# Two-layer graph kernel: node rows of nine edge groups drawn by masked products on TensorE instead of gathered, and the first edge product moved ahead in the step

## What was changed

Nine groups (14, 27, ... 118) are no longer gathered. For each of them SyncE loads the 512 source numbers to all partitions; VectorE subtracts the partition number, and builds 25 masks of 128x512, five in each of five steps, that are one where the source is node 128·hb + partition. TensorE multiplies the masks with the node rows, which are kept in SBUF as three bf16 parts (25 products of 192 columns for each tile, one tile in each of four steps), and VectorE adds the three parts into the rows. VectorE also makes the 128-column one-hots of these groups. Masks, parts and rows lie in columns of A that are not yet in use. The parts are cut in the opening stage, on ScalarE and VectorE. GpSimd skips these groups, and branches on the fast path after eight groups. In every step of TensorE `hidden` of the group two ahead now stands right behind `edge_rows` of the next group. The steps from ten before each drawn group up to it are unrolled.

```diff
+    DRAWN = list(range(14, 127, 13))
+    TILE_JOBS = [(g - 5 + k, -1, g, k, 0, 0) for g in DRAWN for k in range(TILES)]
+    NEAR = sorted(NEAR + TILE_JOBS, key=lambda x: x[0])
+    MASKS_EACH = 5
...
+    for g in DRAWN:
+        busy |= set(range(g - 10, g + 1))
...
+            def gather_if(g, j, turn):
+                if drawn_at(g):
+                    pool.sem_inc(slot_turns, 1)
+                else:
+                    gather(g, j, turn)
...
+            def draw(c):
+                _, _, g, k, _, _ = NEAR[c]
+                pe.wait_ge(masks_done, DRAWN.index(g) + 1)
+                pe.wait_ge(table_parts, 1)
+                wait_from(pe, near_used, c - 1)
+                for hb in range(BLKS):
+                    mm = nc.tensor.matmul(ps[:, 5 + c % 2, 0:PARTS * D], mask_of(hb)[:, k * P:(k + 1) * P], table_rows(hb),
+                                          start=(hb == 0), stop=(hb == BLKS - 1))
+                mm.then_inc(near_done, 1)
...
                     if exists(g + 1):
                         edge_rows(g + 1, nx, True)
+                    if exists(g + 2):
+                        hidden(g + 2, (j + 2) % RING, turn + (j + 2) // RING)
                     if last_of(g):
                         adjacency(g, j, turn)
                         sums(g, sl)
                     else:
                         sums(g, sl)
                         adjacency(g, j, turn)
-                    if exists(g + 2):
-                        hidden(g + 2, (j + 2) % RING, turn + (j + 2) // RING)
...
+            def masks(n, h0, h1):
+                dve.wait_ge(node_found, n + 1)
+                if n:
+                    dve.wait_ge(near_done, LAST_JOB[DRAWN[n - 1]] + 1)
+                for hb in range(h0, h1):
+                    ins = nc.vector.tensor_scalar(mask_of(hb).rearrange("p (a e) -> p a e", a=2), node_of, float(P * hb), None, ALU.is_equal)
+                if h1 == BLKS:
+                    ins.then_inc(masks_done, 1)
...
+            def low_hots(n):
+                if n:
+                    dve.wait_ge(a_done, DRAWN[n - 1] + 1)
+                for k in range(TILES):
+                    ins = nc.vector.tensor_scalar(drawn_hot[:, k, :], iota_k[:, 0:P], drawn_lof[:, k:k + 1], None, ALU.is_equal)
+                ins.then_inc(hot_done, 1)
...
                     if isinstance(g, int):
                         for c in near_at(g - 1):
                             near_add(c)
+                        for n in drawn_at(g + 9):
+                            find_nodes(n)
+                        for m in range(MASKS_EACH):
+                            for n in drawn_at(g + 9 - m):
+                                masks(n, m * MASKS_EACH, (m + 1) * MASKS_EACH)
+                        for n in drawn_at(g + 2):
+                            find_low(n)
+                        for n in drawn_at(g + 1):
+                            low_hots(n)
...
                     add_windows(g, j % SLOTS)
```

More of the change, by code:

```diff
@@ L10 @@
 I32 = mybir.dt.int32
+I16 = mybir.dt.int16
 ALU = mybir.AluOpType
@@ L37, in wait_from, with gnn_kernel @@
         eng.wait_ge(sem, count)
-def gnn_kernel(nc, n_edges, x_nat, x_t, src_cols, dst_rows, dst_cols, ea_t, W1n_two, W2n_b1n, b2n, W1e, b1e, W2e, b2e,
+def gnn_kernel(nc, n_edges, x_nat, x_t, src_cols, src_rows, dst_rows, dst_cols, ea_t, W1n_two, W2n_b1n, b2n, W1e, b1e, W2e, b2e,
                res_w, dp_scale, gamma, beta, W1_t, b1, out):
@@ L76, in gnn_kernel @@
         NEAR += [(READY[n] + STAGES + c // each, n, d0, d1, h0, b0 + nb) for c, (d0, d1, h0) in enumerate(spans)]
+    DRAWN = list(range(14, 127, 13))
+    TILE_JOBS = [(g - 5 + k, -1, g, k, 0, 0) for g in DRAWN for k in range(TILES)]
+    NEAR = sorted(NEAR + TILE_JOBS, key=lambda x: x[0])
+    LAST_JOB = {g: NEAR.index((g - 5 + TILES - 1, -1, g, TILES - 1, 0, 0)) for g in DRAWN}
+    MASKS_EACH = 5
+    XB, XC, XR = 8, (AC - PARTS * D, AC - 2 * PARTS * D), AC - 2 * PARTS * D
+    MC0 = XR - GROUP
+    XG0 = AC - 2 * 2 * D
     assert max(x[0] for x in NEAR) <= GROUPS - 2 and sorted(x[0] for x in NEAR) == [x[0] for x in NEAR]
@@ L185, in gnn_kernel @@
         early.close()
+        EARLY_BLKS = 8
         A = sb("A", [P, BLKS, AC], BF16)
-        EARLY_BLKS = 8
+        drawn = A[:, 0:TILES, XG0:AC].bitcast(F32)
+        drawn_hot = A[:, 0:TILES, XG0 + 2 * D:AC]
+        drawn_src = A[:, 0:EARLY_BLKS, XR:XG0].bitcast(I32)
+        drawn_lo = A[:, 0, XR:XR + 2 * TILES].bitcast(I32)
+        node_of = A[:, TILES:TILES + 2, XG0:AC].bitcast(I16)
+        drawn_lof = cols[:, 11:11 + TILES]
+        part_col = cols[:, 15:16]
         assert 4 * (HALF_COLS + NP + BLKS * D + 2 * SLOTS * GROUP + 2 * GROUPS * TILES + 3 * GROUPS + H + D + 14 * D + 64 + 2 * NCLEAR) <= EARLY_BLKS * AC * 2
@@ L294, in gnn_kernel @@
         root_added = sem("root_added")
+        src_row_loaded = sem("src_row_loaded")
+        node_found = sem("node_found")
+        masks_done = sem("masks_done")
+        hot_done = sem("hot_done")
+        table_cut = sem("table_cut")
+        table_rest = sem("table_rest")
+        table_mid = sem("table_mid")
+        table_parts = sem("table_parts")
+        low_found = sem("low_found")
         near_done = sem("near_done")
@@ L308, in row, with table_part, table_rows, mask_of @@
             return ap.rearrange("p (a d) -> p a d", a=1).to_broadcast([P, nb, D])
+        def table_part(k, upper):
+            n = BLKS - XB
+            b0, b1 = (n, BLKS) if upper else (0, n)
+            return A[:, XB:XB + b1 - b0, XC[upper] + k * D:XC[upper] + (k + 1) * D], xt_sb[:, b0:b1, :]
+        def table_rows(hb):
+            n = BLKS - XB
+            return A[:, XB + hb % n, XC[hb // n]:XC[hb // n] + PARTS * D]
+        def mask_of(hb):
+            return A[:, hb, MC0:MC0 + GROUP]
+        def drawn_at(g):
+            return [n for n, x in enumerate(DRAWN) if isinstance(g, int) and x == g]
         def a_cols(b0, b1, c0, c1):
@@ L324, in steps, with rows_landed, walk @@
                 step(g, g % RING, g // RING)
-        def walk(eng, step):
-            i = 0
+        place = [0]
+        def rows_landed(j, turn, tiles):
+            drawn_there = len([x for x in DRAWN if x % RING == j and x // RING < place[0]])
+            return 16 * TILES * turn + 16 * tiles - 16 * TILES * drawn_there
+        def walk(eng, step, i=0, unrolled=UNROLLED):
             while i < up(GROUPS, RING):
-                if i in UNROLLED:
+                place[0] = i
+                if i in unrolled:
                     for g in range(RING * i, min(RING * (i + 1), GROUPS)):
@@ L334, in walk @@
                 else:
-                    end = min(k for k in UNROLLED if k > i)
+                    end = min(k for k in unrolled if k > i)
                     with eng.Fori(i, end) as t:
@@ L339, in walk @@
                     i = end
+            place[0] = 0
         def stage_of(g, k):
@@ L443, in load_ahead @@
                     sp.dma_start(ea[:, j, :], ea_t[:, bass.ds((g + RING) * P, P)]).then_inc(ea_landed[j], 16)
-                    sp.wait_ge(gathered[j], 16 * TILES * turn + 16 * TILES)
+                    if drawn_at(g):
+                        sp.wait_ge(low_found, drawn_at(g)[0] + 1)
+                    else:
+                        sp.wait_ge(gathered[j], rows_landed(j, turn, TILES))
                     sp.dma_start(idx[:, j, :], src_cols[:, bass.ds((g + RING) * TILES, TILES)]).then_inc(idx_landed[j], 16)
@@ L458, in step @@
                     load_ahead(g, j, turn)
+                    for n in drawn_at(g + 10):
+                        wait_from(sp, node_found, n)
+                        sp.dma_start(drawn_src, src_rows[DRAWN[n]:DRAWN[n] + 1, :].rearrange("a (x y) -> a x y", x=EARLY_BLKS).to_broadcast(
+                            [P, EARLY_BLKS, GROUP // EARLY_BLKS])).then_inc(src_row_loaded, 16)
                     for n in stage_of(g, 0):
@@ L493, in _ @@
                            allow_small_or_imprecise_dtypes=True).then_inc(iotas, 1)
+            nc.gpsimd.iota(part_col, pattern=[[0, 1]], base=0, channel_multiplier=1, allow_small_or_imprecise_dtypes=True).then_inc(iotas, 1)
             nc.gpsimd.memset(ident[:, :], 0.0).then_inc(idents, 1)
@@ L514, in gather @@
                 gather_group(xt_table, idx, xg, gathered, g, j)
-            steps(pool, gather)
+            def gather_if(g, j, turn):
+                if drawn_at(g):
+                    pool.sem_inc(slot_turns, 1)
+                else:
+                    gather(g, j, turn)
+            COMMON = 2
+            for g in range(COMMON * RING):
+                gather(g, g % RING, g // RING)
             pool.wait_ge(flag_made, 1)
             fast = nc.gpsimd.value_load(flags[0:1, 0:1], min_val=0, max_val=1)
-            with pool.If(fast == 0):
+            with pool.If(fast == 1):
+                walk(pool, gather_if, COMMON, {g // RING for g in DRAWN} | {LOOPS, up(GROUPS, RING) - 1})
+            with pool.Else():
```

(66 more changed lines are left out.)

## What the kernel has to compute

```python
x_t  = _mlp2(x, W1n, b1n, W2n, b2n)              # 3125 x 64
e_t  = _mlp2(edge_attr, W1e, b1e, W2e, b2e)      # 103125 x 64
msgs = x_t[src] * e_t * dp_scale
aggregated = segment_sum(msgs, dst, num_segments=3125)
x1  = layernorm(x + (layernorm(x + aggregated * res_w) * gamma + beta))
# second layer: mean of x1[src] over the edges of each dst, two linear maps
h_N = segment_sum(x1[src], dst) / max(deg, 1)
out = layernorm(x1 + concat([x1, h_N], axis=1) @ W.T + b)
```

## Baseline

| what | value |
|---|---|
| median of 3 runs | 1067.11 us (1065.95 to 1072.03) |
| profiled execution: its own time, its span | 1069.67 us, 1067.8 us |
| PE busy | 832.3 us (78%) |
| DVE busy | 586.8 us (55%) |
| POOL busy | 768.2 us (72%) |
| ACT busy | 249.9 us (23%) |
| mean granted clock of TensorE | 0.883 |
| first and last gather issued | 28.46 us, about 1035 us |

### One profiled run, no edit

How to read it: one execution, slowest core, us unless ns; L and a number is a source line. 1 busy time by engine, 2 the same in 40 slices (tenths; PEclk the granted TensorE clock), 3 DMA queues, 4 the chain that set the end, 5 groups by cost and what they waited for, 6 DMA issues and landing times.

```text
span 1067.8 us, 21837 instructions
## 1 busy us (share of the span) xinstructions
PE 832.3 (78%) x7097; PEld 639.6 (60%) x7097; DVE 586.8 (55%) x1947; ACT 249.9 (23%) x753; POOL 768.2 (72%) x817
## 2 busy tenths in 40 slices
PE   7587877778777777887778977868887688877896
PEld 5465655556555555665556755656775566655675
DVE  3665455565445565545465555466555655556665
ACT  2121212222222222221223221222221221222213
POOL 2777777777777777777777777777777777777760
PEclk6699788988888889979888899798899899998998
DMA  5322222222222222222222222222222222222221
GB/s 156 71 70 66 70 66 65 75 65 66 70 65 66 75 66 67 69 65 70 66 70 67 69 66 70 66 72 69 66 68 70 67 68 68 67 71 68 69 52 35
DMA packets 100256, 73.87 MB, mean 69 GB/s; under 512 B 60389, under 2 KB 86629, under 8 KB 100149
## 3 DMA queue, kind: packets, MB, share of 16 engines
q0 software_dynamic: 25792, 52.87, 19.1%
q1 hardware_dynamic: 70869, 18.31, 7.8%
q10 hardware_dynamic: 3488, 1.31, 0.5%
HBM read 69.97 MB, written 2.44 MB: 68 GB/s over the span
## 4 chain that ended last, share of the span: by engine, by line
PE 46%; DMA 22%; issue 11%; POOL 9%; DVE 7%; ACT 4%; DVEq 0%; POOLq 0%; SPq 0%; ACTq 0%
DMA xg<-xt_table,idx 20%; PE ps L765 16%; PE ps L754 11%; PE ps L772 9%; POOL xg L484 9%; PE ps L742 5%; DVE msg L1018 3%; ACT hT L577 3%; PE ps L816 2%; PE ps L718 1%; DVE oh_key L1028 1%; DMA xT<-x_t 1%; DMA idx<-src_cols 1%; ACT fin_sq L594 1%; PE ps L750 1%
## 5 line engine op out<-in xcount | busy, mean ns | idle before, releaser
L484 POOL DMA_INDIRECT xg<-xt_table,idx x806 | 762.2, 946 | 267.0 <-issue 229.2
L754 PE MATMUL ps<-w2e_bd,hT 128*128 128x128 f32 x1616 | 256.7, 307 | 93.0 <-ACT hT L577 92.7
L754 PEld LDWEIGHTS ps<-w2e_bd,hT 128*128 128x128 f32 x1616 | 215.7, 208 | 131.8 <-ACT hT L577 125.9
L576 ACT ACTIVATE hT<-ps,cols 128x256 f32<-128x256 f32 x202 | 95.8, 474 | 767.6 <-PE ps L742 676.6
L1028 DVE TENSOR_SCALAR oh_key<-iota_k,keyf 128x500 bf16<-128x500 f16 x808 | 241.3, 360 | 1.8 <-ACT keyf L560 1.6
L765 PE MATMUL ps<-oh_key,xg 128*128 128x500 bf16 x808 | 239.5, 425 | 1.0 <-DVE A L1043 1.0
L1018 DVE TENSOR_TENSOR msg<-ps,xg 128x256 f32<-128x256 f32 x202 | 85.5, 423 | 278.7 <-DMA xg<-xt_table,idx 245.8
L772 PE MATMUL ps<-oh_rel,msg 128*65 128x20 f32 x1616 | 141.0, 224 | 91.3 <-DVE msg L1018 90.8
L772 PEld LDWEIGHTS ps<-oh_rel,msg 128*65 128x65 f32 x1616 | 131.1, 154 | 113.7 <-DVE msg L1018 113.2
L1043 DVE TENSOR_TENSOR A<-ps,A 128x500 f32 x202 | 137.2, 679 | 108.2 <-PE ps L765 106.5
L742 PEld LDWEIGHTS ps<-ea,w1e_bd 128*128 128x128 f32 x808 | 140.8, 219 | 43.3 <-issue 18.7
(11 more groups left out here) (93 smaller groups left out, 207.2 us busy)
## 6 DMA issues: line engine op xcount, KB each, us to landing
ea<-ea_t SPq DMA_DIRECT2D x202, 64.0 KB
xg<-xt_table,idx POOLq DMA_INDIRECT x806
idx<-src_cols SPq DMA_DIRECT2D x202, 2.0 KB
xt_table<-ident_h ACTq DMA_DIRECT2D x1, 800.0 KB, 11.7
xt_table<-xt_sb SPq DMA_DIRECT2D x6, 128.0 KB, 1.9
out<-acc SPq DMA_DIRECT2D x5, 128.0 KB
xT<-x_t SPq DMA_DIRECT2D x1, 576.0 KB, 7.1
xb<-x_nat SPq DMA_DIRECT2D x4, 128.0 KB
```

The lines of the kernel that those rows point to most:

```text
L484: nc.gpsimd.indirect_dma_start(out=rows[:, j, k, :], out_offset=None, in_=table[:, :], in_offset=bass.IndirectOffsetOnAxis(ap=index[:, j, ...
L576: nc.scalar.activation(hT[:, s, 0, :, :], z, ACT.Relu, bias=b1e_up[:, 0:1], scale=1.0 - SLOPE)
L754: mm = nc.tensor.matmul(ps_e[sl][:, a * P:(a + 1) * P], hT[:, sl, part, a, :], w2e_bd[:, :], start=False, stop=(a == 1 and part == 1))
```

## A guess before measuring

GpSimd's gathers were taken to bound the loop: 1067 less 45 us for nine groups gives a floor of 1022. About two thirds of the 45 us, 30 us, was expected as gain: 1037 us predicted, between 1024 and 1058.

## Measured

Run time went down by 3.3%.

The changed kernel takes 1031.42 us (median of 4 runs, 1027.49 to 1034.43) against 1068.7 us of the kernel before (4 runs): ratio 0.9672, 95% interval 0.9639 to 0.9705, 3.3% faster. The profiled execution took 1027.49 us, its span is 1025.5 us. PE is busy 858.1 us, DVE 660.8 us, POOL 745.6 us; the mean granted clock is 0.916 against 0.883.

A forecast was written before the change was run, and what follows sets the result against it.

The forecast's parts named there:

- What bounds, and the floor: GpSimd's gathers bound the loop; nine groups less take 9 x 4.98 = 45 us off its queue, floor 1022 us.
- Whether the others keep up: Over 13 groups the other engines' steps need 60.9 us against GpSimd's 59.8; 30 of the 45 us are gained.
- the ring of four slots: The four slots even out part of the unevenness between steps, not all; steps that finish a node block lose more.
- that cutting: In the opening, the cutting of the parts should fit in VectorE's waits there.
- The prices: In drawing steps: a tile adds 2.4 us on TensorE, 5.7 us a step; a mask on VectorE takes 360 ns.
- The moved product: In TensorE's step it stands in the 0.72 us wait for ScalarE, leaving 3.1 us, say 3.3 with clock losses.
- The strongest way to slower: On VectorE a mask takes 679 ns, a mask step 6.3 us; kernel ends at about 1103 us; chance of slower 0.07.

## Looking back

### Why the prediction was right about the time and wrong about the loss

**Main cause.** GpSimd's unbroken queue of gathers, 4.98 us for a group of 512 edges, sets the time of the loop; nine groups less make it shorter. From the first gather to the last it went from 1006.6 to 973.0 us, and the time fell by 3.3% (ratio 0.9672, interval 0.9639 to 0.9705). With the nine groups simply left out, undrawn, the queue took 963.1 us and the ratio was 0.9606. With the moved product alone the queue stayed at 1006.8 us and the ratio was 1.0001.

**What bounds, and the floor: right.** The forecast put the floor at 9 x 4.98 = 45 us below the time before. The queue with the groups left out was 43.5 us shorter, with GpSimd never idle over 0.3 us between gathers in the loop.

**Whether the others keep up: the step that failed.** The forecast had the other engines need 60.9 us for 13 groups against GpSimd's 59.8, held that the ring of four slots evens out only part of that, and so gave a third of the 45 us away to waiting. In the changed kernel the ring held up no gather by more than 0.3 us. What was lost, 44.8 - 33.6 = 11.2 us of the queue, was in the gathers themselves: their mean rose from 946 to 960 ns. With 24 of the 25 masks left out in eight of the nine groups, the queue was 7.3 us shorter and the mean gather 951 ns. So two thirds of the loss is the masks on VectorE, beside which gathers last longer, a term that the sum did not have. Another 965.7 - 963.1 = 2.6 us goes with the rest of the drawing, and of that no single part was tried; in the opening a gather beside the cutting of the bf16 parts took 2.34 us. The forecast had that cutting fit into VectorE's waits; but in two drawing kernels with the late opening the gathers of the first 40 us were 2.4 and 2.6 us longer in all than at 945 ns each, in two that cut no parts 0.4 and 0.7 us. The remaining 1.3 us is not assigned. From the first mask of one drawn group to that of the next the changed kernel took 60.7 us on average ((546.55 - 60.74) / 8), close to the forecast's 60.9, but as 12 groups of gathers (59.8 us) and 0.9 us by which gathers were longer, with no wait for the others. That agreement, and with it the forecast of 30 us gained against 33.6 in the queue, is luck: a loss of about the right size was booked on the wrong account. The 37 us between the medians also hold what lies outside the queue: the opening alone differed by 7.0 us between the two profiles.

**The prices.** A tile on TensorE was put at 2.4 us and a step with one at 5.7; they measured 2.22 and 5.1. A mask was put at 360 ns as a one-hot, five at 1.8 us; five in a row took 1.08 to 1.28 us (303 ns for one, overlapping). So the consumers had more room than the forecast gave them.

**The moved product.** The forecast counted the 0.72 us that it frees in TensorE's step as needed for keeping up. It does free it (3.82 to 3.03 us in a step that waits for no gather), but alone it gave a ratio of 1.0001 (0.997 to 1.0033), and with it put back the drawing kernel had 0.9688 (0.9635 to 0.9742). TensorE was not the bound in either.

**The strongest way to slower** was a mask at 679 ns. It measured 303 ns.

**The lock.** That masks make gathers last longer is shown by the run with most of them left out; how is not. The Trainium skill, page "SBUF — State Buffer", section "Who interferes with whom", says that VectorE and GpSimd share a pair of SBUF ports as "an exclusive lock", held for a whole instruction by whichever issues first, and that a `tensor_scalar` can take it. The traces agree in part: a gather that started 0.20 us after the first of a run of masks took 1.70 us and ended 0.82 us after the last of them. The hold is not the masks' own: with most masks left out, two gathers that started 0.13 us ahead of a run of four one-hots took 1.36 us, while these runs took 1.11 and 1.12 us. Elsewhere it was the one-hots that lasted longer: in the kernel before a run of four took up to 1.39 us beside gathers of 0.94. The same shows in the masks, where five took 1.08 or 1.09 us beside the seven longest gathers behind the opening and up to 1.28 beside others. But only about half of the gathers beside masks were held (42 of 81 by over 40 ns), and the one-hots in every step of the kernel before left the gathers at a mean of 946 and a median of 944 ns. No run here takes the port away and leaves the masks, so the mechanism stays open.

### What to carry to other kernels

When one engine's queue runs without a break, price what is taken off it, and then ask what the new work does to the instructions that are left on it: the mean of one against the median, and the longest, tell of that at once. Waits alone don't show it, since an engine that is held inside an instruction counts as busy. A shortening of a step on an engine that waits for the bound (here 0.8 us of TensorE's step) is worth nothing by itself, and an experiment with that part alone says so cheaply.

### What was not expected of the hardware

The opening comes in two lengths, whatever the kernel. In four of six profiles the first gather starts at 28.2 to 28.5 us, in the other two (the changed kernel and the one with the nine groups left out) at 21.2 and 21.5 us. The windows view shows why: the columns are the window, its length, busy us of PE, PEld, DVE, ACT and POOL with counts, the granted clock, the DMA share and GB/s. The kernel before, then the changed one:

```profile
4.00:28.00 24.00, 18.99 (x69) 13.60 (x67) 9.88 (x18) 4.17 (x7) 2.77 (x2) 0.61 0.60 157
```

```profile
4.00:28.00 24.00, 14.35 (x73) 9.26 (x72) 16.14 (x35) 7.40 (x11) 8.21 (x7) 0.85 0.73 169
```

At a granted clock of 0.61 the products of the opening run mostly at 1.2 GHz, at 0.85 mostly at 2.4. The last products of the node rows show it (timeline, the kernel before and the changed one):

```profile
21.23 4.10 PE L718 MATMUL ps<-w2n_sb,hidT 128*128 128x64 f32 x18
```

```profile
15.89 2.22 PE L802 MATMUL ps<-w2n_sb,hidT 128*128 128x64 f32 x18
```

The kernel before stayed at 0.50 from 10 to 24 us of its span with TensorE busy all that time; why the clock fell in four profiles of six is not shown. The kernel with most masks left out (24 of 25 in eight of the nine groups), which cuts the same parts as the changed kernel, had 0.60 there and its first gather at 28.3 us, so it is not the change. This opening is the reason that queue lengths, not spans, are compared above: the spans of the two profiles differ by 42.3 us, the queues by 33.6. The times fall apart likewise: with most masks left out four runs took 1020.0 to 1021.9 us and two 1028.1 to 1030.5, the profiled one, with its late first gather, among these two. So a median of a few runs likely depends on how many had the longer opening; only one run of each kernel was profiled.

The second is the length of the hold: a gather of 0.94 us took up to 2.78 us under an unbroken run of one-hots and masks (in the drawing kernel with the edge product put back), and where masks held it, it ended 0.82 us after the last of them in both cases shown; beside one-hots alone it took 1.36 us and ended 0.11 us after the last of them.
